# Token attention with values in column halves; window attention with six stack buffers and transfers issued by GpSimd

## The diff under test

In the window attention the stacks go round six buffers, the raw outputs `OR` round three, the regrouped outputs `ON` round four. SyncE issues, per group: denominators and half of the previous group's regrouping, then the rows of the maxima, then a stack five groups ahead, then the rest of the regrouping. GpSimd issues the value loads, the store of the inverted denominators and their spread over partitions, and finishes a half image after splitting the maxima instead of before. Stacks are filled with the constant one by one, as f32 words that hold two f16 values each. In the token attention the values of step n - 1 are multiplied in two halves of 256 columns, each behind a pair of score matmuls of step n, and `fill_array` stands ahead of the first pair. The order of the window attention's matmuls is the same before and after.

```diff
@@ window_attention
+    STACKS, OUTS, HALVES = 6, 3, 4
...
-        QK = chip.buf(ctx, "QK", [C, U, 2, S, N], F16)
+        QK = chip.buf(ctx, "QK", [C, STACKS, 2, S, N], F16)
...
-        OR = chip.buf(ctx, "OR", [C, 2, S, N])
+        OR = chip.buf(ctx, "OR", [C, OUTS, S, N])
...
-        ON, RB = chip.buf(ctx, "ON", [C, 2, N]), chip.buf(ctx, "RB", [C, 2, N])
+        ON, RB = chip.buf(ctx, "ON", [C, HALVES, N]), chip.buf(ctx, "RB", [C, 2, N])
...
             @block.sync
...
-                sp.wait_ge(ones_set, 1)
-                load_qk(0, 0)
-                load_v(0, 0)
-                load_qk(0, 1)
-                load_v(0, 1)
-                load_qk(0, 2)
-                load_qk(0, 3)
+                for g in range(5):
+                    sp.wait_ge(ones_set, g + 1)
+                    load_qk(g // U, g % U)
                 sp.wait_ge(mx_free, 20 + 1 + 3)
-                load_rows(0)
-                sp.wait_ge(va_done, 1)
-                load_v(0, 2)
+                load_rows(0, 0)
+                sp.wait_ge(ones_set, STACKS)
 
                 def image(i, kind):
                     for u in range(U):
                         if i or u:
                             sp.wait_ge(st_ready[1], i * STEPS + 4 * u)
-                        if u == 0 and kind != "first":
-                            load_qk(i, 3)
-                        if u and kind != "last":
-                            load_qk(i + 1, u - 1)
+                        prior = (i - (u == 0), (u + 3) % U)
+                        if group(i, u):
+                            load_den(*prior)
+                            regroup(*prior, (0, 1))
                         if kind != "last" or u < 3:
                             sp.wait_ge(mx_free, i * PER + (LEAD + MX[kind]["turn", u, TURNS[u][-1]] + 1 + 3))
-                            load_rows((u + 1) % 4)
-                        if u:
-                            load_den(i, u - 1)
-                            regroup(i, u - 1)
-                        elif kind != "first":
-                            load_den(i - 1, 3)
-                            regroup(i - 1, 3)
-                        if kind != "last" or u < 1:
-                            sp.wait_ge(va_done, i * U + (u + 2))
-                            load_v(i + (u + 3) // 4, (u + 3) % 4)
-                        if u == 3:
-                            spread(i, 0)
-                        if u == 1 and kind != "first":
-                            spread(i - 1, 1)
+                            load_rows(i + (u == 3), (u + 1) % U)
+                        if group(i, u) + 5 < B * U:
+                            load_qk(i + (u + 5) // U, (u + 5) % U)
+                        if group(i, u):
+                            regroup(*prior, (2, 3))
...
             @block.vector
-                nc.vector.memset(KS, MAX_UNIT).then_inc(ones_set, 1)
+                for k in range(STACKS):
+                    nc.vector.memset(KS[:, k].rearrange("p s n -> p (s n)").bitcast(F32), MAX_UNITS).then_inc(ones_set, 1)
...
             @block.gpsimd
             def _(pool):
+                def load_v(i, u):
+                    pool.dma_start(VS[:, u % 2], v_scr[i, u]).then_inc(v_loaded[u % 2], 16)
+
+                def store_inverse(i, h):
+
+                    pool.wait_ge(inverted, i * 2 + (h + 2))
+                    pool.dma_start(d_scr[i, h].rearrange("a p n -> p a n"), RD[:]).then_inc(rd_stored, 16)
+
+                def spread(i, h):
+
+                    pool.wait_ge(rd_stored, 16 * (i * 2 + h + 1))
+                    if i:
+                        pool.wait_ge(x_done, i * 2 + h - 1)
+                    for part in range(2):
+                        src = d_scr[i, h, part].rearrange("(s a) n -> s (a n)", s=8)
+                        pool.dma_start(RB[64 * part:64 * part + 64, h],
+                                       src.unsqueeze(0).to_broadcast([D] + list(src.shape))).then_inc(rb_loaded[h], 16)
+
...
                             expand_v(u + 1)
-                        if u % 2 == 0 and kind != "first":
-                            finish(i - 1, u // 2)
+                        if kind != "last" or u < 1:
+                            pool.wait_ge(va_done, i * U + (u + 2))
+                            load_v(i + (u + 3) // 4, (u + 3) % 4)
+                        if u == 1 and kind != "first":
+                            store_inverse(i - 1, 1)
+                        if u == 3:
+                            store_inverse(i, 0)
                         if kind != "last" or u < 2:
                             split_max(u, i * PER + (LEAD + MX[kind][4 * u + 3, 1] + 1 + 3), i * 12 + (3 * u + 6))
+                        if u == 1 and kind != "first":
+                            spread(i - 1, 1)
+                        if u == 3:
+                            spread(i, 0)
+                        if u == 0 and kind != "first":
+                            finish(i - 1, 0)
+                        if u == 2 and kind != "first":
+                            finish(i - 1, 1)
@@ token_attention
                 def scores(n, a):
                     g, kt = n // KT, n % KT
-                    if a == 1:
+                    if a == 0:
                         fill_array(nc, st_ps[:, a, 1], ident, KS[:, g // 2, 0:HALF])
...
-                def values(i, n, kind):
+                def values(i, n, kind, half):
+
                     g, kt = n // KT, n % KT
-                    if kt == 0:
-                        if g % 2 == 0:
-                            pe.wait_ge(va_done, i * K + (g // 2 + 1))
-                        pe.wait_ge(o_free, i * G + (g + 1))
-                    for a in range(2):
-                        pe.wait_ge(st_free[a], i * st_per(a) + (st_use(n, a, kind) + 2))
+                    if half == 0:
+                        if kt == 0:
+                            if g % 2 == 0:
+                                pe.wait_ge(va_done, i * K + (g // 2 + 1))
+                            pe.wait_ge(o_free, i * G + (g + 1))
+                        for a in range(2):
+                            pe.wait_ge(st_free[a], i * st_per(a) + (st_use(n, a, kind) + 2))
+                    at = slice(2 * C * half, 2 * C * (half + 1))
                     for j in range(4):
-                        mm = nc.tensor.matmul(o_ps[32 * j:32 * j + 32, :], VA[:, g // 2 % 2, kt, j, :], PT[:, n % 2, j, :],
-                                              start=(kt == 0), stop=(kt == KT - 1))
-                    mm.then_inc(pv_done, 1)
+                        mm = nc.tensor.matmul(o_ps[32 * j:32 * j + 32, at], VA[:, g // 2 % 2, kt, j, :], PT[:, n % 2, j, at],
+                                              start=(kt == 0 and half == 0), stop=(kt == KT - 1 and half == 1))
+                    if half:
+                        mm.then_inc(pv_done, 1)
...
                             scores(n, a)
                             for j in pair:
                                 ahead(j)
+                            if n:
+                                values(i, n - 1, kind, a)
+                            elif kind != "first":
+                                values(i - 1, STEPS - 1, "mid", a)
                             if a:
                                 continue
...
-                        if n:
-                            values(i, n - 1, kind)
-                        elif kind != "first":
-                            values(i - 1, STEPS - 1, "mid")
```

More of the change, by code:

```diff
@@ L40 @@
 MAX_UNIT = 32768.0
+MAX_UNITS = 2.0 ** 113 * (1 + 30720 / 2.0 ** 23)
 WARM_UP, WARM_AT = 5, 3
@@ L410, in mx_uses, with group, stack @@
         return numbered(uses)
+    def group(i, u):
+        return i * U + u
+    def stack(i, u):
+        return group(i, u) % STACKS
     MX = {kind: mx_uses(kind) for kind in ("first", "mid", "last")}
@@ L435, in window_attention @@
         o_ps = chip.psum(ctx, "o_ps", [C, HALF])
-        qk_loaded = [chip.sem("qk_loaded") for _ in range(U)]
-        rows_loaded, v_loaded, den_loaded, rb_loaded, regrouped, st_ready, st_free = ([chip.sem(s) for _ in range(2)] for s in (
-            "rows_loaded", "v_loaded", "den_loaded", "rb_loaded", "regrouped", "st_ready", "st_free"))
+        qk_loaded = [chip.sem("qk_loaded") for _ in range(STACKS)]
+        den_loaded, regrouped = ([chip.sem(s) for _ in range(U)] for s in ("den_loaded", "regrouped"))
+        rows_loaded, v_loaded, rb_loaded, st_ready, st_free = ([chip.sem(s) for _ in range(2)] for s in (
+            "rows_loaded", "v_loaded", "rb_loaded", "st_ready", "st_free"))
         (filled, ones_set, mx_ready, mx_free, split, va_done, pv_done, o_free, inverted, rd_stored,
@@ L453, in load_qk, with load_rows @@
                 def load_qk(i, u):
+                    k = stack(i, u)
                     for j in range(4):
[L455 to L461, removed]
+                        sp.dma_start(QK[32 * j:32 * j + STACK, k].rearrange("p o s n -> p o (s n)"),
```

(110 more changed lines are left out.)

2 lines of the change are left out of this document (added).

## What the kernel has to compute

```python
# first block: two shifts, two halves of the channels, windows of 128 positions, 8 heads of 8
attn = softmax(einsum('whqc,whkc->whqk', qw, kw))
ow = einsum('whqk,whkc->whqc', attn, vw) + lw
x = x + (outs[0] + outs[1])
# second: x = x + conv block
# third: all 1024 tokens, 16 heads of 8, 8 images
attn = softmax(einsum('bhqd,bhkd->bhqk', q, k))
out = einsum('bhqk,bhkd->bhqd', attn, v)
t = t + (out @ w_proj + b_proj)
# then experts (gelu), local attention, experts (silu)
```

## Baseline

| | before |
|---|---|
| median of 3 runs | 3906.41 us (3897.05 to 3911.96) |
| profiled execution | 3902.64 us |
| its span | 3900.8 us |
| PE busy | 3362.7 us (86%) |
| VectorE busy | 2734.7 us (70%) |
| ScalarE busy | 2099.7 us (54%) |
| GpSimd busy | 1000.6 us (26%) |
| granted clock of TensorE, 400 to 500, to 600, to 700, to 800 us | 0.79, 0.78, 0.81, 0.76 |
| granted clock of TensorE, 1200 to 1500 us | 1.00 |
| VectorE busy, 1200 to 1500 us | 285.06 us |
| eight regrouping transfers issued by SyncE (at 562.62 us) | 5.12 us |
| maxima in the token attention (VectorE) | 2048 of 683 ns |
| maxima in the window attention (VectorE) | 512 of 684 ns |

### Profiler output for the unedited kernel

The page is one execution under the profiler, slowest core; times in us unless marked ns, Lnnn a source line. Parts: engine busy times, 40 slices in busy tenths (PEclk is TensorE's granted clock), DMA queues, the critical chain, the costliest instruction groups (busy, mean ns, idle before and its releaser), DMA issues. The chain is left out here.

```text
span 3900.8 us, 68078 instructions
## 1 busy us (share of the span) xinstructions
PE 3362.7 (86%) x24815; PEld 1499.4 (38%) x24815; DVE 2734.7 (70%) x4437; ACT 2099.7 (54%) x2668; POOL 1000.6 (26%) x868
## 2 busy tenths in 40 slices
PE   6997778846779999999999999778987949999999
PEld 4664445523522222222222222163356734444444
DVE  3227767646479999999899999443449647777776
ACT  1224667711217777777777777633432325555555
POOL 0001343320000000000000000004420048888887
PEclk9997877868869999999999999979999859999999
DMA  4443555510320000000000100004410114323230
GB/s 149 129 130 85 114 119 117 106 20 0 118 79 16 21 18 25 16 22 21 21 22 16 27 16 16 11 11 151 151 48 0 45 46 114 100 81 101 89 93 27
DMA packets 137471, 243.06 MB, mean 62 GB/s; under 512 B 36776, under 2 KB 49232, under 8 KB 136720
## 3 DMA queue, kind: packets, MB, share of 16 engines
q1 hardware_dynamic: 137232, 239.79, 22.6%
HBM read 167.36 MB, written 56.62 MB: 57 GB/s over the span
## 5 line engine op out<-in xcount | busy, mean ns | idle before, releaser
L1075 DVE TENSOR_REDUCE mxv<-mx_ps 128x1 f32<-128x512 f32 x2048 | 1277.0, 683 | 90.1 <-PE mx_ps L934 71.9
L1050 ACT ACTIVATE PT<-st_ps 128x1024 f32<-128x1024 f32 x1024 | 997.1, 1022 | 297.5 <-PE st_ps L947 297.3
L934 PE MATMUL mx_ps<-KS,QS 24*128 24x512 f16 x2048 | 613.7, 394 | 113.8 <-DVE mxv L1075 96.4
L2024 POOL TENSOR_TENSOR hg<-u,gb 128x512 f32<-128x512 f32 x352 | 580.3, 1654 | 131.5 <-DVE u L1985 101.2
L961 PE MATMUL o_ps<-PT,VA 128*32 128x512 f32 x4096 | 550.9, 610 | 0.5 <-ACT PT L1050 0.5
L947 PE MATMUL st_ps<-QS,KS 26*128 26x512 f16 x2048 | 400.6, 388 | 9.2 <-ACT TX L1040 8.4
L669 DVE TENSOR_REDUCE mxv<-mx_ps 128x4 f32<-128x512 f32 x512 | 319.8, 684 | 122.4 <-PE mx_ps L544 118.1
L1985 DVE TENSOR_TENSOR u<-h_ps,s 128x512 f32<-128x512 f32 x352 | 243.1, 691 | 190.7 <-ACT s L1946 185.6
L1946 ACT ACTIVATE s<-h_ps 128x512 f32<-128x512 f32 x352 | 210.0, 596 | 284.0 <-PE h_ps L1901 284.0
L947 PEld LDWEIGHTS st_ps<-QS,KS 26*128 26x128 f16 x2048 | 96.5, 91 | 559.2 <-issue 481.6
L365 POOL TENSOR_TENSOR mt<-nm,less 128x16 f32<-128x16 f32 x64 | 13.8, 216 | 1113.9 <-DVE nm L1080 1113.9
(11 more groups left out here) (237 smaller groups left out, 4747.2 us busy)
## 6 DMA issues: line engine op xcount, KB each, us to landing
gb<-g SPq DMA_DIRECT2D x64, 512.0 KB, 3.7
gb<-g SPq DMA_DIRECT2D x32, 1024.0 KB, 5.6
QK<-qk SPq DMA_DIRECT2D x128, 192.0 KB
qk<-hl SPq DMA_DIRECT2D x80, 256.0 KB, 3.3
RB<-d SPq DMA_DIRECT2D x48, 256.0 KB, 3.5
gb<-g SPq DMA_DIRECT2D x64, 192.0 KB, 5.7
qk<-hl SPq DMA_DIRECT2D x64, 128.0 KB, 3.2
v<-vs SPq DMA_DIRECT2D x32, 256.0 KB
```

The source lines that it names most:

```text
L934: nc.tensor.matmul(mx_ps[:, use % 3, :], rows(QS, g // 2, j, STACK)[:, t * C:(t + 1) * C], rows(KS, g // 2, j, STACK)[:, half * HALF:(half ...
L1050: nc.scalar.activation(PT[:, n % 2, 2 * a:2 * a + 2], st_ps[:, a], ACT.Exp, scale=1.0 / SHIFT ** 2).then_inc(st_free[a], 1)
L1075: nc.vector.tensor_reduce(mxv[:, g % 2, j, t, half:half + 1], mx_ps[:, slot], AX.X, ALU.max).then_inc(mx_free, 1)
L2024: nc.gpsimd.tensor_tensor(hg[:, n % HG_SLOTS], u[:, n % H_SLOTS], gb[:, s, tile], ALU.mult).then_inc(gated, 1)
```

## On the chip

New time over old: 0.9715, so faster.

The changed kernel takes 3794.47 us (median of 4 runs, 3789.71 to 3797.75) against 3906.4 us: ratio 0.9715, 95% interval 0.9693 to 0.9737, 112 us faster. The profiled executions differ by 110.2 us in their spans, 3900.8 to 3790.6 us.

| stretch, profiled executions | before, us | after, us | difference |
|---|---|---|---|
| start of the kernel to the first maximum matmul of the window attention | 314.7 | 311.0 | -3.7 |
| window attention: to the end of its last copy of `o_ps` | 481.4 | 409.4 | -72.0 |
| its tail: to the first instruction of the next stage | 23.3 | 33.4 | +10.1 |
| convolution, norm, projections: to the first maximum matmul of the token attention | 287.2 | 289.3 | +2.1 |
| token attention: to the end of its last copy of `o_ps` | 1409.3 | 1360.5 | -48.8 |

The account below looks back on a forecast made before the run. The prediction took the window attention to be held by TensorE's waits for rows and the low clock, the token attention by VectorE. It summed 3906 - 80 - 5 - 15 = 3806, say 3810 us, range 3755 to 3865.

Parts of the forecast that it names:

- first load: Window attention's start: setting stacks one by one lets the first load start before the whole 6.88 us memset ends, 5 us.
- the maxima's rows: Window attention: issued ahead of the stack's load, most of TensorE's 58.4 us of waits go, clock follows; 80 of 110 us.
- GpSimd's issuing: Window attention: takes values and spread off SyncE's queue, but GpSimd must issue transfers itself; no size of its own.
- The price of a dear step: Window attention: a step at the low clock, values taking 1.94 us, estimated at 3.2 us against 2.58 at the high clock.
- the token attention is bound by VectorE: Token attention: 12 maxima take 7.57 us, 2.52 us for a step's four; splitting values takes no work from VectorE.
- a hole after the turning: Token attention: VectorE's 0.52 us hole once a group should close with shorter value blocks; 15 us taken.
- The rival: Token attention: more array shape changes, 0.3 us in 512 steps (150 us), make TensorE the bound; about 3955 us; slower 0.04.

## Afterwards

### Why the prediction held, and where it didn't

The kernel became 112 us faster (3906.4 to 3794.5 us) where about 96 us were forecast; the forecast of 3810 us had the right side and its range of 3755 to 3865 us holds the time. Its parts did less well, and that the sum came so near is luck: the window attention was to give 85 us with its first load and gave 62 with its tail, the token attention was to give 15 us and gave 48, and the two misses have opposite signs.

**The main cause: the maxima's rows, and the stacks that came with them, no longer arrive late in the window attention.** The prediction had TensorE waiting for the rows of maxima that a transfer puts under each stack, because they are issued behind a whole stack. That these waits would mostly go and the clock follow held. The waits fell from 58.4 to 10.9 us, the granted clock from 400 to 700 us rose from 0.80 to 0.94, steps with values of 1.94 us went from 31 of 124 to 8 of 119, and the stage from 481.4 to 409.4 us. Putting the stack's load ahead of the rows again, in the otherwise changed kernel, cost 90 us (3884.4 us) and brought 52.0 us of waits back. 80 us were forecast with GpSimd's cost in them; 72 came in the stage, and 62 with its tail.

**The wait was named by half.** The prediction put the 58.4 us down to the rows alone. TensorE waited there for a stack as well, and in eleven of the twelve waits that need one it landed only 0.4 to 1.3 us before the rows. So the swap alone could not pay: made in the kernel before, with nothing else, it took the waits for rows to 1.8 us and made the kernel 37 us slower (3944.7 against 3907.5 us), as TensorE now waited 74.3 us at the same place, 74.0 of them until a stack had landed. Six buffers let the stack be issued five groups ahead, and only then can it stand behind the rows. Six buffers with the old order don't pay either: the window attention took 508.9 us, longer than the 481.4 us of before.

**GpSimd's issuing was counted as a help with a cost, without a size for either.** With these transfers on SyncE again the kernel took 3814.9 us, 20 us more: by the two profiled executions 37 us in the stage, less 10 us at its end. The Trainium skill, "DMA: Bandwidth & Descriptors", section "Issuing engines are not separate DMA queues", says that issuing from several engines only saves the sequencer's time. This case agrees as far as it goes, and shows that the time can be worth having: SyncE sat 3.7 us from the end of its store's issue (543.42 us) to its next one (547.14 us), the next group's rows were issued from 551.60 us, and TensorE waited 3.25 us for them.

**The price of a dear step was too low.** A step at the low clock was estimated at 3.2 us; the median distance is 3.9 us, about 1.25 us above a cheap step. 23 fewer of them are 29 us, and with 47.5 us less waiting that is 76 us, beside the 72 measured.

**The first load.** Setting the stacks one by one was to bring 5 us; the first maximum matmul came 3.7 us earlier.

**The step that failed: "the token attention is bound by VectorE".** 15 us were forecast there, from closing a hole after the turning; 49 us came, and with the window attention alone the kernel took 3842.9 us, 48 us more than with both. Twelve maxima in 7.57 us were read as a full engine. In the same trace 34 of them, merely fed, take 20.42 us, 0.598 us each: four need 2.39 us and a step took 2.52. The step was a loop: the last of four maximum matmuls waits for the first one's slot (1.21 us), and then the last maximum (0.32 us) and the values (0.99 us) stand before the next step's first. In this order of work only what follows the last maximum counts. The change puts one half of the values (0.57 us) and the fill (0.32 us) there: 2.42 us, 0.10 less a step. The hole itself went only from 0.52 to 0.41 us. The loop was then used ahead of a run: with whole values and the fill in that place it gives 2.84 us, and 2.85 us were measured (4012.8 us for the kernel). It was misapplied once: with halves and the fill ahead of the second pair of scores, 15 us less were expected, and the kernel took 3817.8 us, 23 more, at 2.49 us a step. The loop had been looked for behind the second pair only. It closes behind the first pair too, and there the fill now stood (2.41 us); 0.07 us more come ahead of a value half, by the timeline from ScalarE's exponential, which no run isolates.

**The rival, that twice as many changes between matmul shapes cost 0.3 us a step and eat the gain,** was right about a cost and wrong about its size and place. The Trainium skill, "TensorEngine Tiling (Array Packing)", section "Key Properties", says that a change of tiling mode drains the engine. The trace agrees that splitting costs something: two halves take 2 x 0.57 = 1.14 us against 0.99 us whole, 0.15 us more. Whether that is a drain or the second loading of the same weights, no run here tells. And half of it stands in the 1.2 us in which TensorE has to wait for the slot anyway.

**Not forecast:** the window attention's tail grew from 23.3 to 33.4 us, and the stretches without a change by 2.1 us each.

### What to carry to other kernels

Before calling an engine full, find a stretch in which it is only fed and compare the distance between its instructions there. If it is shorter, look for the loop: the instruction that reuses a buffer, the time from that buffer's last use, and what stands between it and the next round. Look for every buffer use that can close such a loop, not only the last one of a round. Moving work from behind the reuse to ahead of it pays, even if the work grows. When a wait is labelled with one transfer, check what else the waiting instruction needs and when that landed. When a small late transfer is moved ahead of a large one, count the groups by which the large one is then still early, and give it buffers first.

### What the runs showed of the hardware that was not expected

The sum of the waits does not tell what they cost in clock. 52.0 us in 23 waits of at most 3.8 us left a granted clock of 0.71 from 400 to 700 us, where 58.4 us in 13 waits of up to 6.9 us had left 0.80. Nor does their number: with the same window attention, 7 waits of 11.1 us in all left 0.89 and 10 waits of 10.9 us left 0.94. Nor the length of one: a wait of 1.39 us was followed by three steps at the low level (1.2 GHz) with values of 1.93 to 1.94 us, one of 2.46 us by a single such step. What decides it, no run here shows.

With GpSimd's transfers in the stage nothing is recorded on any compute engine between its last instruction and the next stage's first. Its last group of adds before (at 816 us) and after:

```profile
815.89 2.48 POOL L752 TENSOR_TENSOR X<-X,ON 64x960 f32<-64x960 f32 x2
819.44 1.28 ACT L158 ACT_TABLE_LOAD   x1 [23.32 <-PEq L73]
```
```profile
730.57 0.80 POOL L722 DMA_DIRECT2D d<-RD  x1 [0.29 <-POOL X L760]
...
743.64 2.48 POOL L760 TENSOR_TENSOR X<-X,ON 64x960 f32<-64x960 f32 x2
753.80 1.28 ACT L159 ACT_TABLE_LOAD   x1 [33.37 <-PEq L74]
```

From the end of the adds to the next stage it is 1.1 us before, 7.7 us after, and with SyncE issuing all of the stage's transfers 1.1 us again (776.70 + 2.48 to 780.27 us). The other part of the longer tail is the order on GpSimd: the store of the last inverse waits until GpSimd has finished the first half image (the inverse is there at 723.9 us, the store is issued at 730.57 us). What GpSimd does in the 7.7 us, no run here shows.
